# Two adapter layers on 8 cores: G turned in f32r, two operands summed by transfers, the first products in halves

## The chip, the cores and the metric

One Trainium2 chip, all 8 cores, each with one batch of the 8; no core talks to another. The metric is the device time of one execution, in microseconds, of the slowest core.

## What is computed

For each batch b, with x of 512 tokens by 2048, everything in fp32:

```python
x = x + ((x @ B0[id0[b]].T) @ A0[id0[b]].T)                    # layer 0, rank 16, 64 adapters
x = x + (x @ W.T + bias) + scale[id1[b]] * ((x @ A1[id1[b]].T) @ B1[id1[b]].T)   # layer 1, rank 16, 8 adapters
```

W is 2048 by 2048. The kernel folds both layers into one large product of the raw x with W + I (the identity is the second residual) and several rank-16 terms: with G = A0 multiplied by W + I, the low-rank part of the output is that of two factors, of which G is one.

## The kernel before

**The large product** is one level of Strassen's scheme in Winograd's form. Tokens and contraction are halved (A11, A12, A21, A22, all of x, held in `x_raw`), and W is taken in 8 strips of 2 x 128 output columns, each of four chunks (128 x 8 x 128, 512 KB): B11, B12, B21, B22. A strip takes 7 products instead of 8. Their left sides are the chunks or sums of them, T1 = B12 - B11, T2 = B22 - T1, T3, T4 = B21 - T2, and their right sides are A11, A12, A22 or sums of x, S1 = A21 + A22, S2, S3, S4. Results come together in PSUM: U1 = P1 + S2 T2 and so on; a bank is seeded with the value of another by a copy on ScalarE (`seed_u1`, `seed_u2`, `seed_u3`).

**Precision.** Each operand is split into a high part, rounded to f32r, and the rest: ScalarE casts (`round_...`, L421 to L566), VectorE subtracts (`rest`, L737). A product is 8 tiles of the contraction by 3 matmuls (high x high, high x low, low x high; `product_step`, L1042, L1044, L1046), so 24 matmuls of 256 columns, or of 272 where 16 columns of A0 ride along to give G.

**Stages.** First the early products (`EARLY`, `early(j)`, j = 0 to 15): P1 (A11 B11) of all 8 strips, whose results go to SBUF (`save_p1`), then P2 (A12 B21) of all 8, into banks seeded with P1 (`seed_p1`). Between them stand the rank-16 products z (`z_part`), the cross terms (`cross_term`, L1112) and the turns. In the first stage product 0 is worked off tile by tile as A11 comes in (`first`), and product 1 is split in two halves. Then the late products (`late(s, i)`), five for each strip, in the order of `LATE_ORDER`: T2, T1, B22, T3, T4 for VectorE and ScalarE from strip 1 on, and T2, T1, T3, B22, T4 on TensorE, written out in the last loop.

**The turn of G.** G of 128 output columns comes out as 128 x 16, in the columns 256 to 272 of a bank. `copy_g` (ScalarE, L509) or `sum_g` (VectorE, L812, for the odd tiles) copies it four times side by side, in fp32, into `gt`; `turn_g` (L1094) multiplies it with the identity in fp32, 64 x 128 out; `round_g` (L515) casts this, and `rest_g` (L820, by L737) leaves the low part in 16 of the 64 rows of `up`. Then the rank matmul (`rank_side`, L1057) adds the low-rank term, and the tile is biased, staged and stored. The term C takes the same way once (L1175).

**The order of the work** is written out by hand: each engine has a fixed sequence, and semaphores carry the rest. SP issues all loads in one queue (`load_x`, `load_raw`, `load_quad`); early chunks go round a ring of 4 raw buffers, later ones into two sets of four (`quads`, even and odd strips), and the quads of strip s + 2 are asked for once all five left sides of strip s are split (`load_quads`). The identity is added to diagonal tiles by VectorE (L763, L886) and POOL (L1031, L1036). POOL also issues three gathers at the start. VectorE makes the sums of x (`sum_s`, L836) and of W (`sum_t`, L861).

Of the kernel before, what the change touches and what calls it, by code (L numbers as in the profile page):

```python
# [5 lines left out]
P = 128  # L6
# [7 lines left out]
TOK = 512  # L14
# [26 lines left out]

H = TOK // 2
# [10 lines left out]
P2_ORDER = [4, 5, 7, 6, 0, 1, 3, 2]  # L53
# [3 lines left out]
def two_adapter_layers(  # L57
# [10 lines left out]
    with ExitStack() as ctx:  # L68
# [32 lines left out]
        gt, _ = sb("gt", [P, GROUPS, RANK])  # L101
        ident, _ = sb("ident", [P, P])
# [21 lines left out]
        ops_a12 = at("ops_a12", xa12_at, [P, 2, 2, KQ, P], F32R)  # L124
        quads1 = at("quads1", x_raw_at, [P, 4, KQ, P])
        ops_x = at("ops_x", x_raw_at + 4 * KQ * TOK, [P, 2, 2, KQ, P], F32R)

        scale = up_raw[:, DIM:DIM + 1]
# [31 lines left out]
        first_landed = sem("first_landed")  # L160
        raw_landed = [sem(f"raw_landed{i}") for i in range(RAW)]
        quad_landed = [[sem(f"quad_landed{g}_{i}") for i in range(4)] for g in range(2)]
        first_diagonal_added = sem("first_diagonal_added")
        p1_diagonal_added = sem("p1_diagonal_added")
        p2_diagonal_added = sem("p2_diagonal_added")
        w1_half_rounded = sem("w1_half_rounded")
        w1_half_ready = sem("w1_half_ready")
        quad_diagonal_added = sem("quad_diagonal_added")
        a11_rounded = sem("a11_rounded")
# [5 lines left out]
        first_rounded = sem("first_rounded")  # L175
        first_ready = sem("first_ready")
# [15 lines left out]
        c_copied = sem("c_copied")  # L192
        c_turned = sem("c_turned")
        c_rounded = sem("c_rounded")
# [6 lines left out]
        p1_seeded = sem("p1_seeded")  # L201
        gt_ready = sem("gt_ready")
        g_turned = sem("g_turned")
        g_rounded = sem("g_rounded")
# [36 lines left out]

        raws = [w_raw[:, i] for i in range(RAW - 1)] + [raw_s4]

        def early_raw(j):
            return raws[ring(j)]

        def early_slot(j):
            return w_ops[:, (j - 1) % OPS]

        def early_bank(j):  # L250
            return banks[4 + EARLY[j][1] % FIRST]

        def raw_wait(engine, j):
            engine.wait_ge(raw_landed[ring(j)], 16 * ((j - 1) // RAW + 1))
# [5 lines left out]
        SUM_ORDER = [(i, half) for i in range(4) for half in range(2)]  # L260
# [8 lines left out]
        LATE_ORDER = [[T2, T3, T4, T1, B22]] + [[T2, T1, B22, T3, T4]] * (STRIPS - 1)  # L269
# [10 lines left out]
        def late_raw(s, i):  # L280
            q = quads[s % 2]
            return (t2_raw(s), q[:, 0], q[:, 2], q[:, 1], q[:, 3])[i]

        def t2_raw(s):

            return w_raw[:, s % 2] if s else x_raw[:, 0:KQ, H:H + P]
# [17 lines left out]

        block = ctx.enter_context(nc.Block())

        @block.sync
        def _(sp):
# [6 lines left out]
            def load_raw(j):  # L315
                if j > RAW:
                    sp.wait_ge(w_ready, j - RAW)
                sp.dma_start(early_raw(j)[:], w_t[early_chunk(j)]).then_inc(raw_landed[ring(j)], 16)

# [3 lines left out]
            def load_quads(s):  # L323
                if s == 1:
                    sp.wait_ge(s_ready, 2 * (S1 + 1))
                    sp.wait_ge(t_ready, 1)
                    sp.wait_ge(t_summed, 4)
                else:
                    sp.wait_ge(t_ready, LATE * (s - 1))
                for i in range(4):  # L330
                    load_quad(s, i)

            def load_quads_2():

                for i, n in ((1, T3), (3, T4), (0, T1), (2, B22)):
                    sp.wait_ge(t_ready, late_nth(0, n) + 1)
                    load_quad(2, i)
# [20 lines left out]
            sp.dma_start(first_raw[:], w_t[early_chunk(0)]).then_inc(first_landed, 16)  # L358
# [4 lines left out]
            sp.wait_ge(gather_issued, 1)  # L363
            load_x(0, 2)
            load_x(0, 3)
            load_raw(1)
            load_raw(2)
            load_raw(3)
            load_x(1, 0)
            load_x(1, 1)  # L370
            load_raw(4)
            load_x(1, 2)
            load_x(1, 3)
# [15 lines left out]
            load_raw(11)  # L389
            sp.wait_ge(product_done, STRIPS)  # L390
# [6 lines left out]
            load_quad(0, 3)  # L397
# [20 lines left out]
        def _(act):  # L418
# [17 lines left out]
            def round_first():  # L436
                act.wait_ge(first_diagonal_added, 1)
                nc.scalar.copy(first_ops[:, 0], first_raw[:]).then_inc(first_rounded, 1)

            def round_w1_half():  # L440
                raw_wait(act, 1)
                act.wait_ge(p1_diagonal_added, 1)
                nc.scalar.copy(early_slot(1)[:, 0, 0:KQ // 2], early_raw(1)[:, 0:KQ // 2]).then_inc(w1_half_rounded, 1)

            def round_w(j):
                k = slice(KQ // 2 if j == 1 else 0, KQ)
                raw_wait(act, j)
# [39 lines left out]
            def copy_c():  # L487

                act.wait_ge(z_done[0], 1)
                nc.scalar.copy(gt[:], z_banks[0][:, H:HX].unsqueeze(1).to_broadcast([P, GROUPS, RANK])  # L490
                                      ).then_inc(c_copied, 1)

            def round_c():
                act.wait_ge(c_turned, 1)
                nc.scalar.copy(cross[:, HALF:P], turned[0:HALF, 0:HALF]).then_inc(c_rounded, 1)
# [5 lines left out]
            def copy_g(i):  # L501

                s = P2_ORDER[i]
# [3 lines left out]
                else:  # L507
                    act.wait_ge(g_turned, i)
                nc.scalar.copy(gt[:], banks[4 + s % FIRST][:, H:HX].unsqueeze(1).to_broadcast([P, GROUPS, RANK])  # L509
                                      ).then_inc(gt_ready, 1)  # L510

            def round_g(n):
                t = g_tile(n)
                act.wait_ge(g_turned, n + 1)
                nc.scalar.copy(up[0:HALF, t * P:(t + 1) * P], turned[0:HALF, G_COLS]).then_inc(g_rounded, 1)  # L515

            def stage_c11(i):
# [4 lines left out]
                nc.scalar.activation(stages[i % STAGE][:], banks[4 + s % FIRST][:, 0:H], ACT.Identity,  # L522
                                     bias=bias_sb[:, 2 * s:2 * s + 1]).then_inc(c11_staged, 1)

            def seed_p1(i):

                s = P2_ORDER[i]
                act.wait_ge(c11_staged, i - FIRST + 1)
                nc.scalar.copy(banks[4 + s][:, 0:HX], u2[:, s]).then_inc(p1_seeded, 1)

            def round_s(i, half):
                to, raw = S_OPERANDS[i]
                k = slice(half * KQ // 2, (half + 1) * KQ // 2)
                act.wait_ge(s_summed, sums_until(i, half))
# [7 lines left out]
            def round_t(s, i):  # L542
                n = late_nth(s, i)
                if i == B22:
                    act.wait_ge(quad_landed[s % 2][2], 16 * (s // 2 + 1))
                    act.wait_ge(quad_diagonal_added, 2 * (s + 1))
                else:
                    act.wait_ge(t_summed, 4 * s + (2, 1, 0, 3, 4)[i])
                if n < 2:

                    act.wait_ge(w_ready, 12)
# [16 lines left out]
            def seed_u1(s):  # L568
                if s == 0:
                    act.wait_ge(z1_ready[0], 1)  # L570
                elif s == 1:
                    act.wait_ge(c11_staged, P2_ORDER.index(0) + 1)
                else:
                    act.wait_ge(posted, 2 * (s - 2) + 1)
                nc.scalar.copy(late_banks(s)[0][:, 0:HX], u2[:, s]).then_inc(u1_seeded, 1)  # L575

            def seed_u2(s):
# [3 lines left out]
                elif s == 1:  # L581
                    act.wait_ge(c11_staged, P2_ORDER.index(1) + 1)
# [689 lines left out]
```

## Time and profile before

| | us |
|---|---|
| median of 3 runs | 209.35 (209.19 to 209.49) |
| the profiled execution | 208.39 |
| its span, slowest core (4) | 206.6 |
| spans of the 8 cores | 203.8 to 206.6 |
| TensorE busy | 199.5 (97%) |
| VectorE busy | 150.2 (73%) |
| ScalarE busy | 104.5 (51%) |
| POOL busy | 22.8 (11%) |
| moved by the DMA engines | 34.73 MB |

The span runs from the first to the last instruction of a core; the execution's own time is 1.8 us longer. Matmuls are pipelined, so the duration of one (about 0.28 us) says little, and the distance between the starts of two is what TensorE spends. An instruction's idle time before it is given with what ended it. PE is TensorE, PEld its loads of weights, DVE VectorE, ACT ScalarE, SP the queue that issues the transfers.

### The profile page before, as it was taken

How to read it: one execution, taken by the hardware profiler on the slowest of the kernel's cores; microseconds unless marked ns; L12 is line 12 of the kernel's file. 1: busy time of each engine (PE TensorE's matmuls, PEld its weight loads, DVE VectorE, ACT ScalarE, POOL GpSimd, SP SyncE). 2: the span in 40 equal slices, each digit the busy share in tenths (PEclk: the TensorE clock that was granted, in tenths of full speed). 3: DMA queues.
4: the chain of work that ended last, by engine and by line, in shares of the span. 5: the costliest groups of instructions: out<-in, count | busy, mean ns of one | idle time of the engine just before them, and what ended most of it. 6: DMA issues, size and time to landing. Idle time of an engine off the chain costs nothing.

```text
span 206.6 us, 3756 instructions; the slowest of 8 cores (203.8 to 206.6 us)
## 1 busy us (share of the span) xinstructions
PE 199.5 (97%) x1503; PEld 190.4 (92%) x1503; DVE 150.2 (73%) x176; ACT 104.5 (51%) x175; POOL 22.8 (11%) x30
## 2 busy tenths in 40 slices
PE   7959999999999999999999999999999999999994
PEld 5749999999989899999998999999999999999994
DVE  1446677879999979879797996687686686684201
ACT  2356495496739757574275453633633633633010
POOL 4020000314200000304011002020030030000000
PEclk9996999999999999999999999999999999999999
DMA  3999999939970007993085492870960860100102
GB/s 56 286 308 233 257 325 318 299 135 247 292 305 26 29 25 162 267 371 117 6 263 216 91 319 77 218 269 0 228 257 0 262 225 25 51 3 25 49 5 76
DMA packets 16465, 34.73 MB, mean 168 GB/s; under 512 B 1952, under 2 KB 10144, under 8 KB 16384
## 3 DMA queue, kind: packets, MB, share of 16 engines
q1 hardware_dynamic: 16240, 33.58, 52.9%
q0 software_dynamic: 208, 0.92, 1.7%
q8 instruction: 12, 0.20, 0.4%
q14 instruction: 5, 0.04, 0.1%
HBM read 30.29 MB, written 4.19 MB: 167 GB/s over the span
## 4 chain that ended last, share of the span: by engine, by line
PE 46%; DVE 2%; ACT 1%; issue 1%; DVEq 0%
PE bank L1042 15%; PE bank L1044 14%; PE bank L1046 14%; PE bank L1094 1%; PE bank L1057 1%; DVE w_ops L737 1%; DVE quads L861 1%; DVE w_raw L861 1%; ACT w_ops L566 1%; ACT stage L603 0%; ACT bank L575 0%; ACT ops_a L566 0%; DVEq L811 0%
## 5 line engine op out<-in xcount | busy, mean ns | idle before, releaser
L1042 PE MATMUL bank<-xa,w_ops 128*128 128x272 f32 (+1 forms) x152 | 44.6, 293 | 0.2 <-ACT bank L591 0.2
L1044 PE MATMUL bank<-xa,w_ops 128*128 128x272 f32 (+1 forms) x152 | 43.7, 288 | 0.0
L1046 PE MATMUL bank<-xa,w_ops 128*128 128x272 f32 (+1 forms) x152 | 43.7, 287 | 0.0
L1042 PE MATMUL bank<-xs,w_ops 128*128 128x272 f32 (+1 forms) x112 | 32.5, 290 | 0.4 <-ACT bank L575 0.4
L1046 PE MATMUL bank<-xs,w_ops 128*128 128x272 f32 (+1 forms) x112 | 32.0, 286 | 0.0
L1044 PE MATMUL bank<-xs,w_ops 128*128 128x272 f32 (+1 forms) x112 | 32.0, 286 | 0.0
L1042 PEld LDWEIGHTS bank<-xa,w_ops 128*128 128x128 f32 x152 | 28.8, 190 | 1.4 <-issue 0.9
L1044 PEld LDWEIGHTS bank<-xa,w_ops 128*128 128x128 f32 x152 | 29.0, 191 | 0.0
L1046 PEld LDWEIGHTS bank<-xa,w_ops 128*128 128x128 f32 x152 | 28.8, 189 | 0.0
L1036 POOL TENSOR_TENSOR quads<-quads,ident 128x128 f32<-128x128 f32 x16 | 14.7, 926 | 106.7 <-DMA quads<-w_t 106.7
L1042 PEld LDWEIGHTS bank<-xs,w_ops 128*128 128x128 f32 x112 | 21.2, 189 | 1.3 <-issue 0.7
L737 DVE TENSOR_TENSOR w_ops<-w_raw,w_ops 128x1024 fp32r<-128x1024 f32 (+1 forms) x16 | 18.5, 1164 | 5.0 <-ACT w_ops L454 3.8
L566 ACT CAST w_ops<-quads 128x1024 fp32r<-128x1024 f32 x15 | 15.8, 1051 | 12.2 <-DVE quads L861 12.2
L737 DVE TENSOR_TENSOR w_ops<-quads,w_ops 128x1024 fp32r<-128x1024 f32 x15 | 18.5, 1233 | 4.5 <-ACT w_ops L566 4.5
L1044 PEld LDWEIGHTS bank<-xs,w_ops 128*128 128x128 f32 x112 | 21.3, 190 | 0.0
L1046 PEld LDWEIGHTS bank<-xs,w_ops 128*128 128x128 f32 x112 | 21.2, 189 | 0.0
L861 DVE TENSOR_TENSOR quads<-quads 128x1024 f32<-128x1024 f32 x16 | 19.7, 1234 | 0.5 <-POOL quads L1036 0.5
L1042 PE MATMUL bank<-xs,ops_a 128*128 128x256 f32 (+1 forms) x64 | 18.5, 289 | 0.0
L1042 PE MATMUL bank<-xs,ops_x 128*128 128x256 f32 (+1 forms) x64 | 18.5, 289 | 0.0
L1046 PE MATMUL bank<-xs,ops_a 128*128 128x256 f32 (+1 forms) x64 | 18.3, 286 | 0.0
L1046 PE MATMUL bank<-xs,ops_x 128*128 128x256 f32 (+1 forms) x64 | 18.3, 286 | 0.0
L1044 PE MATMUL bank<-xs,ops_x 128*128 128x256 f32 (+1 forms) x64 | 18.3, 286 | 0.0
(130 smaller groups left out, 449.8 us busy)
## 6 DMA issues: line engine op xcount, KB each, us to landing
quads<-w_t SPq DMA_DIRECT2D x32, 512.0 KB, 8.2
w_raw<-w_t SPq DMA_DIRECT2D x12, 512.0 KB, 10.0
x_raw<-x_t SPq DMA_DIRECT2D x16, 256.0 KB, 10.4
out_t<-stage SPq DMA_DIRECT2D x32, 128.0 KB, 6.5
raw_s<-w_t SPq DMA_DIRECT2D x3, 512.0 KB, 8.6
first_raw<-w_t SPq DMA_DIRECT2D x1, 512.0 KB, 5.6
ids<-ids_in SPq DMA_DIRECT2D x1, 4.5 KB, 1.7
ids_up<-ids_in SPq DMA_DIRECT2D x1, 2.2 KB, 6.7
```

The lines of the kernel that those rows point to most:

```text
L566: nc.scalar.copy(late_slot(s, i)[:, 0], late_raw(s, i)).then_inc(t_rounded, 1)
L737: nc.vector.tensor_tensor(to, raw, hi.bitcast(F32), ALU.subtract).then_inc(done, 1)
L861: nc.vector.tensor_tensor(to, p, r, ALU.subtract).then_inc(t_summed, 1)
L1036: nc.gpsimd.tensor_tensor(at_, at_, ident[:], ALU.add).then_inc(quad_diagonal_added, 1)
L1042: nc.tensor.matmul(bank_[:, at_], op[:, 0, k], x_op[:, k, 0, at_], start=fresh and k == 0, stop=False, skip_group_check=not fresh)
L1044: nc.tensor.matmul(bank_[:, at_], op[:, 0, k], x_op[:, k, 1, at_], start=False, stop=False, skip_group_check=not fresh)
L1046: return nc.tensor.matmul(bank_[:, at_], op[:, 1, k], x_op[:, k, 0, at_], start=False, stop=stop and k == KQ - 1, skip_group_check=not fresh)
L1057: return nc.tensor.matmul(bank_[:, 0:H], up[:, t * P:(t + 1) * P], zr[:, half * H:(half + 1) * H], start=False, stop=True, skip_group_chec ...
L1094: nc.tensor.matmul(turned[0:HALF, G_COLS], gt[:].rearrange("p g r -> p (g r)"), ident[:], start=True, stop=True).then_inc(g_turned, 1)
```

## The change

Four things are changed together.

1. G is split where it lies, before it is turned: `round_g` casts it three times into `gt`, now f32r and with two slots, `rest_g` puts the low part into a fourth group, `turn_g` multiplies with an f32r identity, and `copy_g` copies the result to `up`. For the odd tiles `sum_g` takes three steps on VectorE. The same holds for C.
2. S1 is no longer summed by VectorE: A21 is loaded once more, over A11, and POOL issues a transfer that adds A22 from HBM. T4 is summed in the same way in each strip: T2, which with its sign changed lies where T4 is to be (T1 is now B12 + B11, T2 = B22 - T1, the seeds of U1 and U3 change sign), gets B21 added by a transfer that POOL issues once T2 is split. In strips 4 to 7 POOL adds the diagonal to it first. B21 is no longer loaded to a buffer of its own.
3. The first four products are done by halves of the contraction: tiles 0 to 3 of products 0 to 3, then tiles 4 to 7; they are loaded, cast and split by halves. The first part of z comes behind all four, the second part behind product 5 instead of product 4.
4. Banks and order: P2 runs in the order 4, 7, 5, 6, 0, 1, 3, 2 in other banks; the turns, rank matmuls and seeds between products 8 and 15 and in strip 0 stand in other places; from strip 1 on `seed_u1` of the next strip stands ahead of the cast of T3.

```diff
-P2_ORDER = [4, 5, 7, 6, 0, 1, 3, 2]
+P2_ORDER = [4, 7, 5, 6, 0, 1, 3, 2]
+P2_BANKS = [4, 7, 5, 6, 2, 4, 7, 5]
...
-        gt, _ = sb("gt", [P, GROUPS, RANK])
-        ident, _ = sb("ident", [P, P])
+        gt, _ = sb("gt", [P, 2, GROUPS, RANK], F32R)
+        ident_r, _ = sb("ident", [P, P], F32R)
...
+        HALVES = [(part, j) for part in range(2) for j in range(FIRST)]
...
-        LATE_ORDER = [[T2, T3, T4, T1, B22]] + [[T2, T1, B22, T3, T4]] * (STRIPS - 1)
+        LATE_ORDER = [[T2, T3, T1, T4, B22]] + [[T2, T1, B22, T3, T4]] * (STRIPS - 1)
...
@@ sync
-                for i in range(4):
+                for i in range(3):
                     load_quad(s, i)
...
+            load_half(0, 1)
+            load_half(0, 2)
+            load_x(0, 2)
+            load_half(0, 3)
+            load_x(0, 3)
+            for j in range(FIRST):
+                load_half(1, j)
...
+            sp.wait_ge(s_summed, sums_until(S3, 1))
+            sp.dma_start(a11, x_t[:, 0:KQ, H:TOK]).then_inc(s1_begun, 16)
             sp.wait_ge(product_done, STRIPS)
             load_quad(0, 0)
...
@@ scalar
+            def round_g(i):
+
                 act.wait_ge(product_done, STRIPS + i + 1)
                 if i == 0:
                     act.wait_ge(c_turned, 1)
+                elif i > 1:
+                    act.wait_ge(g_turned, i - 1)
+                nc.scalar.copy(gt_hi(i), three(p2_bank(i)[:, H:HX])).then_inc(gt_rounded, 1)
...
+            def copy_g(n):
                 t = g_tile(n)
                 act.wait_ge(g_turned, n + 1)
+                nc.scalar.copy(up[0:HALF, t * P:(t + 1) * P], turned[0:HALF, G_COLS]).then_inc(g_ready, 1)
...
+                elif i == T4:
+                    act.wait_ge(t4_summed, 16 * (s + 1))
...
                 if more:
+                    seed_u1(s + 1)
                     round_t(s + 1, T3)
-                    seed_u1(s + 1)
                     round_t(s + 1, T4)
...
@@ vector
+                nc.vector.tensor_tensor(gt_hi(n), three(b), three(p5), ALU.add).then_inc(odd_rounded, 1)
+                dve.wait_ge(odd_rounded, s + 1)
+                nc.vector.tensor_tensor(g_part[:], b, gt[:, n % 2, 1].bitcast(F32), ALU.subtract).then_inc(odd_parted, 1)
+                dve.wait_ge(odd_parted, s + 1)
+                nc.vector.tensor_tensor(gt_lo(n), g_part[:], p5, ALU.add).then_inc(gt_ready, 1)
...
-                to, p, r = ((b11, b12, b11), (t2, b22, b11), (b12, b12, b22), (b21, b21, t2))[i]
-                nc.vector.tensor_tensor(to, p, r, ALU.subtract).then_inc(t_summed, 1)
+                to, p, r, op = ((b11, b12, b11, ALU.add), (t2, b22, b11, ALU.subtract), (b12, b12, b22, ALU.subtract))[i]
+                nc.vector.tensor_tensor(to, p, r, op).then_inc(t_summed, 1)
...
@@ gpsimd
+                if s == 0:
+                    pool.wait_ge(s1_begun, 16)
+                    pool.dma_start(a11, x_t[:, KQ:KC, H:TOK], accum_op=ALU.add).then_inc(s1_summed, 16)
+                t4 = late_raw(s, T4)
+                pool.wait_ge(t_ready, late_nth(s, T2) + 1)
+                if 2 * s >= KQ:
+                    at_ = t4[:, 2 * s % KQ]
+                    nc.gpsimd.tensor_tensor(at_, at_, ident, ALU.add).then_inc(t4_diagonal_added, 1)
+                    pool.wait_ge(t4_diagonal_added, s - KQ // 2 + 1)
+                pool.dma_start(t4, w_t[quad_chunk(s, 3)], accum_op=ALU.add).then_inc(t4_summed, 16)
...
@@ tensor
-                nc.tensor.matmul(turned[0:HALF, G_COLS], gt[:].rearrange("p g r -> p (g r)"), ident[:],
-                                 start=True, stop=True).then_inc(g_turned, 1)
+                nc.tensor.matmul(turned[0:HALF, G_COLS], gt_all(n), ident_r[:], start=True, stop=True
+                                 ).then_inc(g_turned, 1)
...
-            first()
+            for part, j in HALVES:
+                first_half(part, j)
             pe.wait_ge(down_ready, 2)
             z_part(z_banks[0], xa11, 0, HX, True).then_inc(z1_begun, 1)
-            early(1, lambda: pe.wait_ge(w_ready, 1))
-            early(2)
-            early(3)
             early(4)
+            early(5)
             pe.wait_ge(a12_ready, UNITS)
             pe.wait_ge(A0_ready, 2)
             z_part(z_banks[0], xa12, KQ, HX, False).then_inc(z_done[0], 1)
-            early(5)
...
```

## Rows read from the trace of the kernel before

**Rows 1.** From the page: the span, and the busy time of the engines.

```profile
span 206.6 us, 3756 instructions; the slowest of 8 cores (203.8 to 206.6 us)
...
PE 199.5 (97%) x1503; PEld 190.4 (92%) x1503; DVE 150.2 (73%) x176; ACT 104.5 (51%) x175; POOL 22.8 (11%) x30
```

**Rows 2.** Busy time by window: window, length, then busy us and count by engine, TensorE's clock, DMA.

```profile
50.00:60.00 10.00, 10.00 (x78) 9.37 (x77) 9.93 (x10) 5.76 (x11) 2.29 (x2) 1.00 0.97 329
130.00:150.00 20.00, 20.00 (x164) 19.69 (x163) 14.71 (x18) 10.40 (x15) 1.43 (x2) 1.00 0.62 186
```

**Rows 3.** Timeline of TensorE: start us, us, line, out<-in, tile: product 5, C's turn.

```profile
34.42 0.29 PE L1042 MATMUL bank<-xa,w_ops 128*128 128x272 f32 x1
...
37.51 0.33 PE L1175 MATMUL bank<-ident,gt 128*64 128x64 f32 x2
```

**Rows 4.** Timeline of ScalarE and VectorE: cast and split of raw 5.

```profile
28.73 1.05 ACT L454 CAST w_ops<-w_raw 128x1024 fp32r<-128x1024 f32 x1
...
29.82 1.22 DVE L737 TENSOR_TENSOR w_ops<-w_raw,w_ops 128x1024 fp32r<-128x1024 f32 x1 [0.36 <-ACT w_ops L454]
```

**Rows 5.** Timeline of TensorE around the turn of strip 2's G.

```profile
127.85 0.28 PE L1046 MATMUL bank<-xs,ops_x 128*128 128x256 f32 x1
128.07 0.43 PE L1094 MATMUL bank<-ident,gt 128*64 128x128 f32 x2
...
128.66 0.29 PE L1044 MATMUL bank<-xs,w_ops 128*128 128x272 f32 x1
```

**Rows 6.** Timeline of TensorE around the first cross term.

```profile
40.76 0.29 PE L1046 MATMUL bank<-xa,w_ops 128*128 128x272 f32 x1
40.98 0.38 PE L1112 MATMUL bank<-zr,cross 64*128 64x256 f32 x1
...
41.52 0.29 PE L1044 MATMUL bank<-xa,w_ops 128*128 128x272 f32 x1
```

**Rows 7.** Timeline of TensorE at a rank matmul.

```profile
65.54 0.28 PE L1057 MATMUL bank<-zr,up 128*128 128x256 f32 x1
65.66 0.29 PE L1042 MATMUL bank<-xa,w_ops 128*128 128x272 f32 x1
```

**Rows 8.** Timeline of VectorE (splits of raw 10 and T2 of strip 0), and of TensorE there.

```profile
47.46 1.38 DVE L737 TENSOR_TENSOR w_ops<-w_raw,w_ops 128x1024 fp32r<-128x1024 f32 x1
...
66.08 1.22 DVE L737 TENSOR_TENSOR ops_s<-x_raw,ops_s 128x1024 fp32r<-128x1024 f32 x1
...
69.23 0.28 PE L1042 MATMUL bank<-xs,ops_s 128*128 128x256 f32 x1
```

**Rows 9.** Timeline of TensorE: T2 of strip 1, T4 of strip 1, T2 of strip 2.

```profile
92.88 0.28 PE L1042 MATMUL bank<-xs,ops_a 128*128 128x256 f32 x1
...
105.78 0.36 PE L1042 MATMUL bank<-xa,w_ops 128*128 128x256 f32 x1 [0.16 <-ACT bank L591]
...
109.44 0.36 PE L1042 MATMUL bank<-xs,w_ops 128*128 128x256 f32 x1 [0.44 <-ACT bank L575]
```

**Rows 10.** Timeline of VectorE and of ScalarE from T4 of strip 2 to strip 3.

```profile
112.84 1.23 DVE L737 TENSOR_TENSOR ops_x<-quads,ops_x 128x1024 fp32r<-128x1024 f32 x1 [1.11 <-ACT ops_x L566]
113.98 1.22 DVE L861 TENSOR_TENSOR quads<-quads 128x1024 f32<-128x1024 f32 x1
...
117.65 1.23 DVE L737 TENSOR_TENSOR ops_x<-w_raw,ops_x 128x1024 fp32r<-128x1024 f32 x1 [0.33 <-ACT ops_x L566]
...
116.56 1.05 ACT L566 CAST ops_x<-w_raw 128x1024 fp32r<-128x1024 f32 x1 [2.92 <-DVE w_raw L861]
...
119.69 0.38 ACT L591 COPY bank<-bank 128x256 f32<-128x256 f32 x1
```

**Rows 11.** POOL's gather issue, page group of POOL's diagonals, landing times of line 321's transfers.

```profile
3.11 1.12 POOL L1014 DMA_INDIRECT adp<-ba_in,rows  x1 [1.64 <-DVE rows L882]
...
L1036 POOL TENSOR_TENSOR quads<-quads,ident 128x128 f32<-128x128 f32 x16 | 14.7, 926 | 106.7 <-DMA quads<-w_t 106.7
...
DMA to landing us min/median/max: 4.9/8.2/12.5
```

More of the change, by code:

```diff
@@ L303, in two_adapter_layers, with gt_hi, gt_lo, gt_all @@
         G_COLS = slice(3 * P, 4 * P)
+        def gt_hi(n):
+            return gt[:, n % 2, 1:GROUPS]
+        def gt_lo(n):
+            return gt[:, n % 2, 0]
+        def gt_all(n):
+            return gt[:, n % 2].rearrange("p g r -> p (g r)")
+        def three(cols):
+            return cols.unsqueeze(1).to_broadcast([P, GROUPS - 1, RANK])
         block = ctx.enter_context(nc.Block())
@@ L533, in round_s @@
                 k = slice(half * KQ // 2, (half + 1) * KQ // 2)
-                act.wait_ge(s_summed, sums_until(i, half))
+                if i == S1:
+                    act.wait_ge(s1_summed, 16)
+                else:
+                    act.wait_ge(s_summed, sums_until(i, half))
                 if i == S4:
@@ L1058, in rank_side, with first_half @@
                                         start=False, stop=True, skip_group_check=True)
-            def first():
-                pe.wait_ge(A0_ready, 1)
-                pe.wait_ge(first_ready, 1)
-                for k in range(KQ):
-                    if k % 2 == 0:
+            def first_half(part, j):
+                if part == 0 and j == 0:
+                    pe.wait_ge(A0_ready, 1)
+                pe.wait_ge(half_ready, HALVES.index((part, j)) + 1)
+                for k in range(KQ)[half_k(part)]:
+                    if k % 2 == 0 and j == 0:
                         pe.wait_ge(a11_ready, k // 2 + 1)
-                    last = product_step(early_bank(0), first_ops, xa11, k, slice(0, HX), True, True)
-                last.then_inc(product_done, 1)
+                    last = product_step(early_bank(j), early_slot(j), xa11, k, slice(0, HX), True, True)
+                if part == 1:
+                    last.then_inc(product_done, 1)
             def early(j, between=None):
@@ L1086, in early, with turn_c @@
                     product(bank_, early_slot(j), xa12, HX, fresh=False, between=between).then_inc(product_done, 1)
+            def turn_c():
+                pe.wait_ge(gt_ready, 1)
+                nc.tensor.matmul(turned[0:HALF, 0:HALF], gt_all(0), ident_r[:, HALF:P], start=True, stop=True
+                                 ).then_inc(c_turned, 1)
             def turn_g(n):
-                pe.wait_ge(gt_ready, n + 1)
+                pe.wait_ge(gt_ready, n + 2)
                 if n:
@@ L1137, in late @@
                     pe.wait_ge(u2_seeded, s + 1)
-                    last = product(c, late_slot(s, i), xs3, fresh=False)
+                    last = product(c, late_slot(s, i), xs3, fresh=False, between=between)
                 elif i == B22:
```

448 lines of the change are left out of this document (213 added, 235 removed).

## The prediction

> **What bounds the kernel now.** I read the page's busy shares first: TensorE is busy 199.5 of 206.6 us [rows 1]. Busy time of pipelined matmuls proves little, so the windows come next: between 130 and 150 us one matmul starts every 20/164 = 0.122 us, with no gap, while VectorE has 14.7 of 20 us of work; between 50 and 60 us VectorE has 9.93 of 10 [rows 2]. So TensorE sets the end, and VectorE is the nearest second, most of all in the stage from 47 to 75 us. Then I looked for the places where TensorE's starts are further apart than 0.12 to 0.13 us. There are four kinds: the start, the 17 turns, the two cross terms, and two waits for ScalarE's seeds at 105.78 and 109.44 us.
>
> **The turns.** Around a turn of G the matmul ahead of it starts at 127.85 and the second one behind it at 128.66, 0.81 us where two spacings (0.25) would do: a turn costs 0.56 us [rows 5]. 16 turns of G and the shorter one of C (37.51 us, [rows 3], some 0.46 by the same reading) take 9.4 us off TensorE. The change leaves their number, and makes each one pass of f32r over 128 columns. What such a turn costs no row shows. From below: a rank matmul (f32r, 128x128 tile, 256 columns) is followed by the next start after 0.12 us [rows 7], so 128 columns cost at most that if nothing drains. From above: the cross term is f32r too, but of tile 64*128; there, too, the starts are apart on both sides, and it costs 41.52 - 40.76 - 0.25 = 0.51 us [rows 6]; half its columns are worth some 0.05, so 0.46. I take 0.13, as the turn then has no fp32 pass and the rank matmul is its nearest row in type and number of rows of the array; 0.46 stays as the other end and as a rival. The saving is 0.43 each.
> The Trainium skill speaks against it: TensorEngine Tiling, Key Properties, says that a change of tiling mode drains TensorE, and 128x64 is one of its modes; the trace agrees for 64*128 [rows 6]. PSUM — Partial Sum Buffer, The four PSUM rules, mentions that float32r matmuls force the full column group, by which 128x64 would be no other mode; no row here shows it. By the first the turns give 1.7 us, by the second 7.3.
>
> **The start.** The same bytes come in, cut in halves, so that TensorE can work on four products as soon as half of each is there. What it gains is read where the orders meet again: before, the sixth product starts at 34.42 after product 5 and the second part of z, and ends at the turn of C, 37.51 [rows 3]. After, it goes ahead of that part of z. Its weights are cast at 28.73 and split by 29.82 + 1.22 = 31.04 with no wait for a transfer [rows 4], and since raw 5 follows the same bytes as before, I let that stand. 24 + 16 matmuls at 0.125 end at 36.05: 1.4 us earlier. TensorE should be there in time (12 us for four products from about 11, 2 for z, 3 for product 4). Ends: 0 (the halves come too slowly, or TensorE, idle between them, falls to the lower clock) and 3.4 (raw 5 in by 27).
>
> **VectorE between 47 and 67 us** is without a gap, from 47.46 to the T2 of strip 0, ready at 66.08 + 1.22 = 67.3; TensorE takes it at 69.23 [rows 8]. The change takes one sum of S1 and one split (1.14 each, the spacing in [rows 10]) out of what goes ahead of it and leaves some 0.3 idle for the cast: ready at 65.3. TensorE, ahead by 1.4 + 0.33 (C) + 4 x 0.56 - 3 x 0.13 = 3.6, comes at 65.6. So VectorE lets it through, with nothing to spare.
>
> **Down to strip 1**: turns 4 to 7 cost 2.24 before, turns 3 to 7 cost 0.65 after: ahead by 5.2, so T2 of strip 1 starts at 92.88 [rows 9] - 5.2 = 87.7. **To the end**: 8 turns at 0.43 give 3.4. The waits at 105.78 and 109.44 (0.39 and 0.66 over a spacing, [rows 9]) go, 1.05: the first seed no longer has a late VectorE ahead of it, the second is moved ahead of T3's cast. Sum 9.7.
>
> **What stands beside.** VectorE loses 2 sums of S1, 8 sums of T4 and 16 small splits of G, and gets 8 small splits and 16 small steps in the sums of G: hidden by its idle quarter, and some 10 us lighter. ScalarE's copies keep their number. SP waits in addition for S3's second sum, ahead of its wait for product 8, so nothing queued behind it (quads, raws 12 to 15) is late; its 1 MB and POOL's 1 MB for S1 have the time from there to S1's cast, which follows strip 0's T3. POOL now issues 9 transfers, 1.1 us each by its gather [rows 11], 4 of them behind a diagonal.
>
> **The loop that the change adds.** T4 of a strip now waits for a transfer that can't be issued before T2 of that strip is split, and VectorE and ScalarE meet T4 ahead of the next strip's T2, in order. From split T2 to the next strip's split T2: POOL 1.1, the transfer X, cast 1.05, split 1.14, two sums 2.3, cast 1.05, split 1.22 [rows 10, 11] = 7.9 + X, and 0.9 more in strips 4 to 7 for POOL's diagonal (mean 0.93, [rows 11]). From the first matmul of strip 2's T2 at 109.44 [rows 9] to the last of strip 3's at 127.85 [rows 5] are 18.4 us, 23 spacings of 0.12 more than a strip; so a strip takes TensorE 15.6 us, and 15.1 with the cheaper turn. X is not in the trace. 512 KB from SP take 4.9, 8.2 and 12.5 us to land (least, median, most, [rows 11]), the longer ones as the last of four. I take 6: the transfer starts some 6 us after three others, and as many bytes in all move as before; a read of the destination may add to it. At 6 the loop (13.9, 14.8) is below 15.1. But the seed of U3 stands behind the next strip's T2, 119.69 - 116.56 = 3.1 us after its cast starts [rows 10], and T4's product needs it 12.4 us into a strip; with T2 of strip 1 split at about 88, strip 1 then waits X - 4.9 = 1.1 us and strip 2 0.3. Sum: 9.7 - 1.4 = 8.3 us.
>
> The profiled execution took 208.39 (span 206.6 and 1.8 around it), 0.96 under the median of 209.35. 8.3 less from either: 200.1, or 201.05 as a median. 0.2% (0.4 us) is what a measurement can tell from no change.
>
> **Rivals.**
> - The drain stays: turns at 0.46. Then 17 x 0.10 + 1.4 + 1.05 = 4.1 us, 205.2; TensorE is slower and the loop is covered. For it: the 64*128 row. Against it: that row differs in rows of the array, not in columns. 0.28.
> - The loop binds a little, X about 7.3. By the chain of strips 1 to 7 the last T4 product is later by 6X - 36.4 us (six loops of 7.9 + X, three diagonals, against five strips of 15.1 and 12.4): 7.4 us off 9.7, 207.0. 0.12.
> - Slower: the same loop at the median landing, X = 8.2: 12.8 us lost, 9.7 won, 212.4. It decides from X = 7.7 on. For it: the median itself, and an accumulating transfer has to read where it writes. Against: least 4.9, and transfers on an idle queue have no three others ahead. 0.12.
> - The start gives nothing: 202.5. 0.05.
> - All is taken back by VectorE or by S1's transfer landing too late: no change. 0.03.
>
> **Numbers.** The forecast has 0.40, with its own range of 199.3 (X = 5) to 203. The range of 8 in 10 takes in the drain and the lightly bound loop: 199.3 to 207.2. Faster 0.84, same 0.04, slower 0.12.
>
> **What would show it.** Right: the matmul form of the turn starts 0.12 to 0.15 us from its neighbours, product 5 ends by 36; T2 of strip 1 starts near 88; waits of TensorE for the seed of U3 in strips 1 and 2 only; strips 15.1 us apart. The drain: 0.2 us gaps on both sides of each turn. The loop: ScalarE idle ahead of T4's cast with the transfer as its releaser, in every strip, and TensorE waiting for U3's seed or for T2 in strips 3 to 7. I am wrong if the start costs time by a long stretch at the lower clock, or if the S1 transfer holds up ScalarE.

## The result and the profile after

The changed kernel took 215.09 us in the median of 4 runs against 209.42 of the kernel before on the same chip: 1.0233 of it, 95% interval 1.0153 to 1.0313. The forecast was 201.0 and reached to 207.2. Timed again later it was 1.0166 [1.0111, 1.0221]: slower, by 3.5 to 4.9 us. In some executions the cores of one die ran at a lower granted clock and took some per cent longer (224.07 here), and ratios leave such executions out.

The profiled execution took 214.84, its span on the slowest core (3) is 213.0. The page's span, busy times and chain:

```profile
span 213.0 us, 3724 instructions; the slowest of 8 cores (204.3 to 213.0 us)
...
PE 194.2 (91%) x1486; PEld 188.5 (89%) x1486; DVE 141.4 (66%) x177; ACT 103.3 (49%) x178; POOL 31.1 (15%) x39
...
DMA 31%; PE 21%; DVE 14%; ACT 12%; SPq 9%; issue 8%; POOL 3%; DVEq 0%; ACTq 0%
```

TensorE and VectorE have less to do than in [rows 1], 5.3 and 8.8 us, and the span is 6.4 longer. The chain that ended last goes through transfers for 31% of it, and through SP's issuing for 9%. Busy time by window (columns as in [rows 2]):

```profile
10.00:15.00 5.00, 2.13 (x9) 2.13 (x10) 2.20 (x5) 2.31 (x5) 0.00 (x0) 0.65 0.89 235
15.00:20.00 5.00, 5.00 (x30) 5.00 (x29) 3.09 (x6) 2.86 (x5) 0.00 (x0) 0.67 0.85 195
...
50.00:60.00 10.00, 9.44 (x76) 9.26 (x75) 8.85 (x9) 8.50 (x12) 2.87 (x3) 1.00 0.97 298
130.00:150.00 20.00, 20.00 (x166) 20.00 (x165) 12.67 (x16) 7.42 (x12) 4.16 (x4) 1.00 0.60 156
```

**The turns** came as forecast. TensorE around the turn of strip 2's G, against [rows 5]:

```profile
133.63 0.28 PE L1092 MATMUL bank<-xs,ops_x 128*128 128x256 f32 x1
133.75 0.22 PE L1144 MATMUL bank<-ident,gt 128*64 128x128 f32 x1
133.81 0.34 PE L1088 MATMUL bank<-xs,w_ops 128*128 128x272 f32 x1
133.99 0.29 PE L1090 MATMUL bank<-xs,w_ops 128*128 128x272 f32 x1
```

From 133.63 to 133.99 are 0.36 us, two spacings (0.25) and 0.11 for the turn, where it was 0.56. There is no gap on either side: between 128*128 neighbours this f32r pass on a 128*64 tile shows no drain.
By the Trainium skill (TensorEngine Tiling, Key Properties) a change of tiling mode drains TensorE; the row does not show it for this turn. The Trainium skill (PSUM — Partial Sum Buffer, The four PSUM rules) mentions that float32r matmuls force the full column group. The row fits the second, without proving that this is the reason.

**What came late.** ScalarE's cast of raw 5, the turn of C, and T2 of strips 0 and 1 (timelines of ScalarE and TensorE; [rows 4, 3, 8, 9]):

```profile
31.61 1.05 ACT L497 CAST w_ops<-w_raw 128x1024 fp32r<-128x1024 f32 x1 [2.37 <-DMA w_raw<-w_t]
```

```profile
43.28 0.24 PE L1135 MATMUL bank<-ident,gt 128*64 128x64 f32 x1 [1.02 <-DVE gt L788]
...
73.58 0.36 PE L1088 MATMUL bank<-xs,ops_s 128*128 128x256 f32 x1 [1.36 <-ACT bank L621]
...
97.14 0.36 PE L1088 MATMUL bank<-xs,ops_a 128*128 128x256 f32 x1 [1.43 <-DVE ops_a L788]
```

T2 of strip 1 was forecast for 87.7 and starts at 97.14; it was 92.88. Raw 5 is late by its transfer, T2 of strip 0 waits for its seed by ScalarE, that of strip 1 for VectorE.

The chain of waits of the same core shows what the start hangs on (start us, us, what; L434 issues the load of the bias):

```profile
10.86 10.50 DMA w_raw<-w_t
...
37.27 2.75 SPq L434
40.06 9.69 DMA w_raw<-w_t
```

The second half of chunk 1, asked for at 10.86, lands 10.50 us later. Behind it come casts and splits that release a raw buffer, then SP's loads one after the other up to 40.06, where chunk 10 is asked for. Over the 8 cores raw 5 is asked for at 18.0 before and at 21.0 after, chunk 10 at 32.6 and 38.2.

**The loop.** From strip 1 on the same chain follows the loop through T4's transfer, whose landing time is the prediction's X:

```profile
97.31 6.09 DMA quads<-w_t
104.57 1.08 issue
105.64 1.23 DVE quads L903
107.00 1.24 DVE quads L903
108.25 1.06 ACT w_ops L612
109.34 1.24 DVE w_ops L788
110.86 8.42 DMA quads<-w_t
...
126.76 7.29 DMA quads<-w_t
...
141.31 1.40 POOL quads L1080
142.99 6.33 DMA quads<-w_t
...
158.26 7.36 DMA quads<-w_t
...
174.54 8.28 DMA quads<-w_t
```

The six transfers of T4 on this core take 6.09 to 8.42 us, 7.3 in the mean; over all 8 cores the same six take 5.3 to 8.4, 6.9 in the mean. One round is 110.86 - 97.31 = 13.55 with X = 6.09, 15.90 with 8.42 and 142.99 - 126.76 = 16.23 with 7.29 and the diagonal: 7.5 + X, and 1.5 more from strip 4 on. TensorE needs 15.1. ScalarE stands ahead of T4's casts for 31 us, as forecast (its waits: for what, us, times, longest):

```profile
ACT ops_a L612 <- DMA quads<-w_t: 10.7, 2, 6.4
ACT ops_x L612 <- DMA quads<-w_t: 10.4, 2, 5.5
ACT w_ops L612 <- DMA quads<-w_t: 9.9, 3, 4.5
```

### The profile page after: what moved, and what is told of

It is laid out like the page before. It is cut to its first block, busy times and chain, and to the rows that moved or that the text cites. A ratio compares the mean times of both kernels' runs of the same rounds, so it can differ in the third digit from the quotient of the medians.

```text
span 213.0 us, 3724 instructions; the slowest of 8 cores (204.3 to 213.0 us)
## 1 busy us (share of the span) xinstructions
PE 194.2 (91%) x1486; PEld 188.5 (89%) x1486; DVE 141.4 (66%) x177; ACT 103.3 (49%) x178; POOL 31.1 (15%) x39
## 3 DMA queue, kind: packets, MB, share of 16 engines
q0 software_dynamic: 2400, 6.16, 16.5%
## 4 chain that ended last, share of the span: by engine, by line
DMA 31%; PE 21%; DVE 14%; ACT 12%; SPq 9%; issue 8%; POOL 3%; DVEq 0%; ACTq 0%
DMA quads<-w_t 21%; DMA w_raw<-w_t 9%; DVE quads L903 8%; PE bank L1088 7%; PE bank L1090 6%; PE bank L1092 6%; SPq L356 5%; ACT w_ops L612 3%; DVE w_ops L788 3%; ACT ops_a L612 2%; POOL quads L1080 2%; SPq L363 2%; ACT ops_x L612 2%; SPq L366 1%; SPq L434 1%
## 5 line engine op out<-in xcount | busy, mean ns | idle before, releaser
L903 DVE TENSOR_TENSOR quads<-quads 128x1024 f32<-128x1024 f32 x24 | 31.7, 1322 | 1.1
L788 DVE TENSOR_TENSOR w_ops<-quads,w_ops 128x1024 fp32r<-128x1024 f32 x18 | 22.1, 1237 | 12.1 <-ACT w_ops L612 12.1
L612 ACT CAST w_ops<-quads 128x1024 fp32r<-128x1024 f32 x18 | 18.8, 1054 | 22.5 <-DVE quads L903 12.6
L1088 PEld LDWEIGHTS bank<-xs,w_ops 128*128 128x128 f32 x112 | 21.2, 189 | 0.0
L788 DVE TENSOR_TENSOR w_ops<-w_raw,w_ops 128x1024 fp32r<-128x1024 f32 (+1 forms) x15 | 15.2, 1014 | 8.6 <-ACT w_ops L497 4.8
L1088 PE MATMUL bank<-xs,ops_a 128*128 128x256 f32 (+1 forms) x64 | 18.4, 288 | 1.4 <-DVE ops_a L788 1.4
L612 ACT CAST ops_x<-quads 128x1024 fp32r<-128x1024 f32 x10 | 10.4, 1049 | 19.2 <-DMA quads<-w_t 10.4
L788 DVE TENSOR_TENSOR ops_a<-quads,ops_a 128x1024 fp32r<-128x1024 f32 x10 | 12.0, 1220 | 10.6 <-ACT ops_a L612 10.6
L612 ACT CAST ops_a<-quads 128x1024 fp32r<-128x1024 f32 x10 | 10.4, 1050 | 17.8 <-DMA quads<-w_t 10.7
L788 DVE TENSOR_TENSOR ops_x<-quads,ops_x 128x1024 fp32r<-128x1024 f32 x10 | 12.0, 1221 | 9.6 <-ACT ops_x L612 9.6
L1088 PE MATMUL bank<-xs,ops_x 128*128 128x256 f32 (+1 forms) x64 | 18.4, 287 | 0.0
```

The lines of the kernel that those rows point to most:

```text
L612: nc.scalar.copy(late_slot(s, i)[:, 0], late_raw(s, i)).then_inc(t_rounded, 1)
L788: nc.vector.tensor_tensor(to, raw, hi.bitcast(F32), ALU.subtract).then_inc(done, 1)
L903: nc.vector.tensor_tensor(to, p, r, op).then_inc(t_summed, 1)
L1088: nc.tensor.matmul(bank_[:, at_], op[:, 0, k], x_op[:, k, 0, at_], start=fresh and k == 0, stop=False, skip_group_check=not fresh)
```

## The experiments

All ratios are to the kernel before, timed between the runs of the others on the same chip (its medians were 210.65, 208.56, 209.0 and 209.92 in the four groups). "T2(0)" is the start of the first matmul of strip 0's T2, "end" TensorE's last one, both means over the 8 cores of the profiled run. Intervals are at 95%. A core's granted clock was 0.92 to 1.00 of 2.4 GHz over the span in the first group and 0.97 to 1.00 in the others.

| kernel | ratio | interval | T2(0) | end |
|---|---|---|---|---|
| before | 1 | | 68.2 | 202.6 |
| after | 1.0233 | 1.0153 to 1.0313 | 71.7 | 205.6 |
| after_again | 1.0166 | 1.0111 to 1.0221 | 70.4 | 205.0 |
| e_nostart | 0.9976 | 0.9922 to 1.0029 | 68.4 | 203.8 |
| e_whole | 1.0044 | 0.9991 to 1.0097 | 70.6 | 204.3 |
| e_rows | 1.00, two runs | none | 68.9 | 204.2 |
| e_not4 | 1.01, two runs | none | 72.3 | 205.4 |
| e_turns | 0.9866 | 0.9812 to 0.9920 | 66.7 | 198.7 |
| e_nosums | 1.0073 | 1.0028 to 1.0117 | 71.2 | 203.3 |
| e_nos1 | 1.0169 | 1.0119 to 1.0220 | 71.4 | 206.2 |
| e_best | 0.9748 | 0.9714 to 0.9781 | 66.7 | 197.2 |
| e_nodiag | 1.0102 | 1.0046 to 1.0159 | 70.4 | 202.5 |
| e_nosums_whole | 1.0018 | 0.9985 to 1.0051 | 70.0 | 202.2 |
| e_halforder | 1.0227 | 1.0186 to 1.0267 | 71.9 | 206.3 |
| e_inorder | 0.9870 | 0.9839 to 0.9901 | 68.5 | 200.8 |
| e_loopplus | 1.0342 | 1.0285 to 1.0400 | 72.3 | 207.8 |
| e_best_s1 | 0.9780 | 0.9747 to 0.9814 | 67.5 | 198.5 |

### First group: one part undone

**e_nostart**, the old start in the changed kernel:

```diff
-            load_half(0, 0)
+            sp.dma_start(first_raw[:], w_t[early_chunk(0)]).then_inc(first_landed, 16)
...
-            for part, j in HALVES:
-                first_half(part, j)
+            first()
```

> The changed kernel with the old start: first four chunks loaded whole, in the old order of transfers, the old order of ScalarE and VectorE up to raw 6, first product whole. Turns, S1 and T4 stay as changed. Theory (the halved start costs 4 to 5 us and nothing behind it gives them back): 215.1 less 4.5, 210 to 211.5; first product from 10.3 to 11.2, T2 of strip 0 at 66 to 68 against 71.7. Rival (the loop through T4's transfer sets the pace of strips 1 to 7 whatever the start does, and eats the gain): T2 of strip 0 as early, but the end within 1.5 of the changed kernel, 213.5 to 215.5.

Measured 0.9976, 210.37 us, as the theory had it, and the rival's 213.5 to 215.5 is out: against the kernel before, the start is about all that the changed kernel loses. In the profiled runs T2(0) is 3.3 us earlier and the end only 1.8, but this run had the lower clock of the first group, in which the changed kernel was not timed; the second group sizes the start.

**e_whole**, whole transfers for the first four chunks, work by halves:

```diff
-                sp.dma_start(early_raw(j)[:, half_k(part)], w_t[early_chunk(j)][:, half_k(part)]
-                             ).then_inc(half_landed[HALVES.index((part, j))], 16)
+                sp.dma_start(early_raw(j)[:], w_t[early_chunk(j)]).then_inc(half_landed[j], 16)
```

> The changed kernel with its first four chunks each in one transfer (rows of 4 KB for a partition, not two times 2 KB), the products still by halves. Theory (smaller rows carry fewer bytes in the first 25 us: 208, 235, 195, 210 GB/s against 277, 279, 228, 244 of before): the rate is back at 250 or more, and the time falls by 3 to 4 to 211 to 212. Rival (the order of work by halves and of the transfers costs the start, not the rows): the rate stays near 210 or the time stays within 1 of 215.

Measured 1.0044, 211.68 us, within what the theory gave; the changed kernel's 1.0166 and 1.0233 are from other timings, and the third group has a smaller gain for the same step.

**e_rows**, the kernel before with the same four chunks in two transfers each:

```diff
+                for k in (slice(0, KQ // 2), slice(KQ // 2, KQ)) if j < FIRST else (slice(0, KQ),):
+                    sp.dma_start(early_raw(j)[:, k], w_t[early_chunk(j)][:, k]).then_inc(raw_landed[ring(j)], 16)
```

> The kernel before with its first four chunks each in two transfers of half the contraction, both waited for: the row size and four more transfers alone. Theory (rows of 2 KB are slower): the rate in 5 to 25 us falls towards 210 to 230 GB/s, first product a little later, 211.5 to 213.5. Rival (rows make no difference): 209 to 210.2.

GB/s of a core, mean over the 8, by windows of 5 us:

| | 5 to 10 | 10 to 15 | 15 to 20 | 20 to 25 |
|---|---|---|---|---|
| before | 274 | 300 | 224 | 283 |
| e_rows | 286 | 282 | 218 | 334 |
| after | 215 | 224 | 229 | 263 |
| e_whole | 290 | 267 | 340 | 165 |
| e_halforder | 295 | 206 | 225 | 275 |
| e_inorder | 294 | 290 | 303 | 285 |

My theory of the rows fell: e_rows moves as much as the kernel before, with rows of 2 KB, and its two comparable runs, 210.56 and 210.70, stand beside a mean of 210.75 of the kernel before.
The Trainium skill (Perfetto Trace Analysis, DMA Optimizations) says that batching small transfers into larger ones, 2 KB into 4 or 8 KB, can raise the throughput a lot. The transfers here are of 256 and 512 KB, and their rows cut from 4 to 2 KB show no such difference in e_rows. e_whole has the rate back up to 20 us, then 165 GB/s: something else stops the queue.

**e_not4**, T4 by VectorE again:

```diff
-                pool.dma_start(t4, w_t[quad_chunk(s, 3)], accum_op=ALU.add).then_inc(t4_summed, 16)
...
+                                (b21, b21, t2, ALU.add))[i]
```

> The changed kernel with T4 summed by VectorE again (four loads a strip, T2 in its own buffer, GpSimd adds the diagonal of B21 ahead of the sum). Start, turns and S1 stay as changed. Theory (the loop costs 3 to 8 us from T2 of strip 0 to the end, 136.4 where 128 is the work): 208 to 211, ScalarE's 31 us of waits for T4's transfer gone, strips 15.1 to 15.3 apart. Rival (ScalarE's wait is slack, and VectorE's eight sums of 1.2 us come back as waits for operands): 213.5 to 216.

Its two comparable runs, 214.47 and 212.67, are 1.013 of the kernel before and stand at the rival's 213.5 to 216, on cores at 0.92 to 0.98 of the clock, with the changed kernel not timed beside them. It settles nothing by itself; e_nosums and e_nos1 do.

### Second group: the parts put on one by one

**e_turns** is the change without its start and without both sums by transfer (the edits of e_nostart and e_not4, and S1 as here), **e_nosums** has the new start, **e_nos1** in addition T4 by transfer, and the changed kernel S1 too:

```diff
-            sp.dma_start(a11, x_t[:, 0:KQ, H:TOK]).then_inc(s1_begun, 16)
...
-                    pool.dma_start(a11, x_t[:, KQ:KC, H:TOK], accum_op=ALU.add).then_inc(s1_summed, 16)
...
+                                S1: (h11, h22, h11, ALU.add), S4: (h12, h12, h22, ALU.subtract)}[i]
```

> The turns alone: f32r turns with their split casts, the new order of the P2 products and of their turns, with the old start, S1 and T4 summed by VectorE. Theory (turns without drain save 0.4 to 0.45 us each in strips 1 to 7, where the undisturbed cores of the changed kernel without T4's transfer run 15.1 to 15.3 us a strip against 15.7, and part of it before): 4 to 6 us under the kernel before, ratio 0.972 to 0.982. Rival (VectorE's queue up to T2 of strip 1 eats all that is saved there and the casts of three groups cost it the rest): ratio 0.99 or more.

> The turns and the start by halves, S1 and T4 summed by VectorE. Theory (the halved start costs about 3.3 us at T2 of strip 0, and nothing behind it absorbs them): 3 to 5 us over the kernel with the turns alone, ratio 0.987 to 1.003. Rival (the start's delay is taken up by waits for VectorE behind it): within 1 us of the kernel with the turns alone.

> The changed kernel with S1 summed by VectorE again, T4 still by transfer. Theory (the 1 MB reload and the 11 us accumulate release S1 late, so the four quads of strip 1 are issued at 80.9 and not 76.7 and T2 of strip 1 starts 0.5 us late; and the reload takes a place in the queue ahead of the quads of strip 0): 1 to 2 us under the changed kernel. Rival (VectorE's two sums of 1.2 us cost as much as the transfer did): within 0.7 of it.

> The changed kernel itself once more, on the chip of the other three. Both theories: 1.01 to 1.03 of the kernel before, as first measured (1.023).

One after the other: 0.9866, 1.0073, 1.0169, 1.0166. Of 208.56 us, the turns give 2.8, the start takes 4.3, T4's transfer 2.0 (2.7 by the time from T2(0) to the end), S1's nothing (the rival). The turns gave less than the 4 to 6 expected; TensorE's waits in e_turns (core 3: for what, us, times, longest) name the places:

```profile
PE bank L1081 <- ACT bank L628: 1.4, 1, 1.4
PE bank L1081 <- ACT bank L612: 1.4, 1, 1.4
PE bank L1081 <- DVE ops_a L775: 1.3, 1, 1.3
```

Seeds of T4 of strip 1 and of T2 of strip 0, and VectorE's split of T2 of strip 1. Turn to turn of the odd G, strips 1 to 6, mean of the cores:

| | 1 | 2 | 3 | 4 | 5 | 6 |
|---|---|---|---|---|---|---|
| before | 16.5 | 15.6 | 15.5 | 15.6 | 15.6 | 15.5 |
| e_nosums | 16.9 | 15.1 | 15.1 | 15.1 | 15.1 | 15.1 |
| after_again | 15.6 | 16.1 | 15.4 | 15.8 | 15.8 | 16.2 |
| e_nodiag | 15.5 | 16.1 | 15.2 | 15.1 | 15.2 | 15.2 |
| e_loopplus | 17.4 | 15.8 | 15.3 | 15.7 | 15.8 | 15.9 |

### Third and fourth group: the causes

**e_best**, the three waits of e_turns by order alone:

```diff
+            seed_u1(0)
             round_t(0, T2)
             round_w(14)
             round_g(4)
             round_w(15)
-            seed_u1(0)
...
             rest_g(3)
+            sum_s(S1, 0)
             rest_t(0, T2)
             rest_w(14)
             rest_g(4)
-            sum_s(S1, 0)
...
             sum_t(1, 1)
+            sum_t(1, 2)
             rest_t(1, T2)
             rest_t(1, T1)
-            sum_t(1, 2)
```

and likewise the seed of T4 of strip 1 between the casts of T2 and T1 of strip 2.

> The kernel with the turns alone, with three of its waits taken out by order: ScalarE seeds the bank of T2 of strip 0 ahead of that operand's cast (TensorE waited 1.4 us for it at 65.2), one S1 sum fills VectorE's 1.1 us of waiting for that cast and the T3 sum of strip 1 its like before T2 of strip 1 (TensorE waited 1.55 at 88.9), and ScalarE seeds the bank of T4 of strip 1 between two casts, not behind both (1.55 at 102.7). Theory (these waits set the end): 2.5 to 4 us under the kernel with the turns alone, ratio 0.967 to 0.976. Rival (VectorE's queue is full up to 107 us, so that a wait moved turns up at the next product): within 1 us of it, 0.982 to 0.99.

0.9748: 203.84 us, 5.2 below the kernel before and the fastest of all. Its waits on core 3:

```profile
PE bank L1082 <- DVE ops_a L776: 1.3, 1, 1.3
PE bank L1082 <- DVE ops_s L776: 0.5, 1, 0.5
```

Both seeds are gone from the list; strip 1 takes 15.1 instead of 16.8. T2 of strip 1 still waits for VectorE.

**e_nodiag** (in this kernel T4's identity in strips 4 to 7 is left out of the result) and **e_loopplus** take one GpSimd step out of the loop and put one in:

```diff
-                if 2 * s >= KQ:
-                    at_ = t4[:, 2 * s % KQ]
-                    nc.gpsimd.tensor_tensor(at_, at_, ident, ALU.add).then_inc(t4_diagonal_added, 1)
```

```diff
+                if 0 < 2 * s < KQ:
+                    at_ = t4[:, 0]
+                    nc.gpsimd.affine_select(out=at_, in_=at_, compare_op=ALU.not_equal, fill=1.0, base=4 * P,
+                                            pattern=[[-1, P]], channel_multiplier=1).then_inc(late_padded, 1)
```

> The changed kernel without the identity that GpSimd adds to T4 in strips 4 to 7 (that part of the result is left out), so that the transfer is issued 1.4 to 1.7 us sooner in those strips and nothing else moves. Theory (the loop T2 rest, transfer, cast, rest, sums, T2 rest of the next strip sets the pace of these strips, 15.8 us against 15.13 where VectorE sums): each of the strips 4 to 7 shorter by up to what it lies above 15.13, in sum 1.5 to 3 us less, ratio 1.003 to 1.010. Rival (the loop has slack and the loss is the queues' or VectorE's): no change, 1.0166 within 0.3 per cent.

> The changed kernel with one more GpSimd operation on a 128x128 tile, which changes no value, ahead of T4's transfer in strips 1 to 3, as strips 4 to 7 have one (1.4 us and 0.3 behind it). Theory (the loop binds, and each us in it comes through): strips 1 to 3 become 0.3 to 1.5 us longer each, 1.5 to 4 us in sum, ratio 1.022 to 1.033. Rival (only the later strips are bound; the early ones have slack of 1.7): ratio 1.0166 within 0.3 per cent.

1.0102 and 1.0342 around 1.0166 (three groups, two chips). Without the diagonal strips 4 to 6 take 15.1 to 15.2, TensorE's own pace, and the chain of waits (slowest core, 2) leaves the loop:

```profile
109.32 7.35 DMA quads<-w_t
...
124.14 8.25 DMA quads<-w_t
...
140.90 0.36 PE bank L1083
...
205.19 0.47 ACT stage L649
```

From 140.90 on it is TensorE's. The ratio is at the theory's upper end. That answers for the later strips: the loop binds there, and the diagonal with it. The added step takes 1.15 us. Strip 1 goes from 15.6 to 17.4, but strips 2 and 3 take no more time than in after_again, where their transfers of T4 landed in 7.6 and 7.7 us, here in 6.2 and 6.6 (means of the cores). Strips 1 to 6 together gain 1.0 us, less than the theory's 1.5. The 1.0342 is no measure of the step: 1.9 us lie ahead of T2(0), which the edit doesn't touch, and the two shortest of its seven runs, 214.40 and 215.97, are 1.025 of the kernel before.

**e_nosums_whole** is e_nosums with e_whole's transfers, **e_halforder** is e_rows with the six transfers of chunks 1 to 3 in another order, and **e_inorder** is e_nosums_whole worked chunk after chunk (with the casts, the splits and the loads of x in the order that this asks for):

```diff
+            for part in range(2):
+                for j in range(1, FIRST):
+                    load_half(j, part)
```

```diff
-        HALVES = [(part, j) for part in range(2) for j in range(FIRST)]
+        HALVES = [(part, j) for j in range(FIRST) for part in range(2)]
```

> The kernel with the turns and the start by halves, no sums by transfer, with the first four chunks each in one transfer of 4 KB rows. Theory (half transfers in the order first halves, then second halves carry less: 206, 235, 195 GB/s from 5 to 20 us where whole ones carry 280, 305, 223): T2 of strip 0 back from 71.2 to 67 to 68 and 3 us less, ratio 0.990 to 0.997. Rival (the rate is a symptom; what counts is that raw buffer 1 is released, and raw 5 asked for, only after the second half of chunk 1 is cast, 20.8 against 18.8 us, and that all four products end late): the rate comes back and T2 of strip 0 stays above 69.5, ratio 1.001 to 1.007.

> The kernel before with chunk 0 in two transfers and chunks 1 to 3 in six, first halves of all three and then second halves; the work stays whole. Against the run with the same six transfers by chunk, which moved 286, 282, 218 GB/s from 5 to 20 us. Theory (a second half that doesn't follow its first half at once is slower): the rate in 5 to 20 us falls to 205 to 240 GB/s. Rival (the order of the halves is indifferent to the rate, and something else in the changed kernel holds the queue): 270 or more in 5 to 15 us. In both cases some time is lost, as chunk 1 is whole only at the fourth transfer: 1.005 to 1.02.

> The kernel with the turns and whole transfers of the first four chunks, their work still by halves, but chunk after chunk (0a 0b 1a 1b 2a 2b 3a 3b), not first halves of all four and then second halves; x parts ahead of chunk 1 as in the old start. Against the same with all first halves first (T2 of strip 0 at 70.0 on average, raw 5 asked for at 20.5, 163 GB/s from 20 to 25 us, 1.0018) and the old start (66.7, 16.7, 0.9866). Theory (chunk 1 is cast whole too late, so that its raw buffer, and with it raw 5 and all that is queued behind it on SyncE, waits while the DMA engines stand half idle): raw 5 is asked for by 18.8, T2 of strip 0 at 66.5 to 67.5, ratio 0.986 to 0.991. Rival (the halving itself costs it, by its eight more casts and rests and the gaps of TensorE between halves): T2 of strip 0 stays at 69 or later, ratio 0.998 to 1.004.

SP's queue at raw 5 (and 6), core 3, in e_turns, e_nosums and e_inorder:

```profile
17.45 2.94 SPq L357 DMA_DIRECT2D w_raw<-w_t  x2
```

```profile
20.79 0.34 SPq L362 DMA_DIRECT2D w_raw<-w_t  x1
```

```profile
17.38 3.10 SPq L362 DMA_DIRECT2D w_raw<-w_t  x2
```

Windows of e_nosums_whole on the same core:

```profile
15.00:20.00 5.00, 3.11 (x23) 2.88 (x23) 3.36 (x6) 3.85 (x7) 0.00 (x0) 1.00 0.96 330
20.00:25.00 5.00, 5.00 (x42) 5.00 (x41) 3.28 (x10) 3.24 (x7) 0.00 (x0) 1.00 0.45 134
```

On this core nothing is asked for from 12.2 to 20.5 us, the last of what was has landed by 21.2, and the DMA engines are busy 45% of the time from 20 to 25, because raw 5 uses the buffer of chunk 1, whose second half is split last but two. Over the 8 cores raw 5 is asked for at 17.6 in e_turns and e_inorder and at 21.2 in e_nosums and e_nosums_whole.

The rate comes back in e_nosums_whole and T2(0) stays at 70.0, so its theory is out and its rival holds. With chunk after chunk, work by halves costs nothing that the ratios can tell (0.9870 against 0.9866, intervals of 0.6 to 1.1 us either way), against 1.0018 with all first halves first. In its profiled run T2(0) is 1.8 later than in e_turns, 1.6 on the five cores that had the full clock from 10 to 20 us, so some cost may be left; 68.5 lies between theory and rival. Whole transfers without that order win 0.5%, which is within the intervals.

The last early chunk is asked for at 53.8 in e_turns, 58.5 in e_nosums, 57.3 in e_nosums_whole and 55.5 in e_inorder: later than in e_turns by 4.7, 3.5 and 1.7 us, and T2(0) by 4.5, 3.3 and 1.8. The start's delay reaches strip 0 through the ring of raw buffers. The edit of e_inorder moves casts, splits, products and loads of x together, so the release of one buffer isn't tested apart from the rest of the order.

In e_halforder the order of the six transfers alone takes 282 GB/s down to 206 between 10 and 15 us, and 2.3% of the time, a little more than expected; why a second half that doesn't follow its first is slower isn't settled.

**e_best_s1** puts S1's two transfers into e_best, GpSimd's ahead of the diagonals of the strips.

> The fastest kernel so far (turns, old start, three waits taken out by order, 0.9748) with S1 summed by the two transfers, GpSimd's issued ahead of the strips' diagonals. VectorE loses 2.3 us of sums ahead of T2 of strip 1, for which TensorE still waits 1.5 us. Theory (that wait is VectorE's full queue): T2 of strip 1 one us earlier, ratio 0.968 to 0.973. Rival (S1 by transfer costs as much as it saves, as it did in the changed kernel, through the later release of x and the quads of strip 1): 0.9735 to 0.978.

0.9780, the rival. T2(0) to the next odd turn takes 26.7 to 27.2 us on seven cores (29.9 on one, at a clock of 0.94 there) against 26.7 to 26.9 in e_best: 2.3 us less of VectorE ahead of T2 of strip 1 don't bring it forward. VectorE's timeline on core 3 shows where they go: ahead of the split of T2 of strip 0 it waits 1.47 us for ScalarE's cast instead of 0.46, and ahead of that of T3 1.12 us instead of not at all; the second wait is 1.1 us on all cores. So what was freed is spent in waiting for ScalarE.

## Why the prediction was wrong

- **The turns' cost: right**, 0.11 for 0.13, and no drain (chance 0.28 for it). Strips 2 to 6 are 15.1 as worked out.
- **"VectorE between 47 and 67 us ... lets it through" and the way down to strip 1: wrong.** T2 of strip 0 should come 3.6 us earlier, T2 of strip 1 5.2. Without the start's 1.4 that is 2.2 and 3.8. In e_turns, where VectorE still makes the sums, they came 1.5 and 1.4 earlier, from T2 of strip 0 to the next odd turn took 26.9 for 26.8, and strip 1 took 0.3 more. I counted VectorE's work and TensorE's lead, not ScalarE's order: the seed of T2 behind two casts (1.4) and that of strip 1's T4 behind two (1.4); and T2 of strip 1 was at VectorE's limit. I had the waits at 105.78 and 109.44 go; one stood again. Together 2.8 us by the ratios instead of 8.3 (the 9.7 less the start).
- **The start, "raw 5 follows the same bytes": the step that decided.** +1.4 forecast, -4.3 measured. Raw 5 follows also the release of chunk 1's buffer, and the halves in round robin put that 3.6 us off. I named SP's new wait and what is queued behind it, and missed the old wait, whose condition the change moves. The lowest end that I gave was 0, so no rival had a start that costs. The lower clock (0.65 and 0.67 on core 3 from 10 to 20 us) was there, but on core 3 of e_nosums, at 1.00 throughout, T2(0) is 5.0 us later than in e_turns. Of the 4.3 us about 3 lie in the order (e_inorder against e_nosums_whole); that the buffer's release alone decides is argued from the traces.
- **The loop: the mechanism was right, the terms mis-sized.** X was 6.9 in the mean of the cores (7.3 on the slowest), not 6, and the diagonal 1.5, not 0.9; the rest 7.5 for 7.9. It cost 2.0 us for 1.4 by the ratios, and 2.9 at the mean end. The terms named for 6X - 36.4 give 6X - 37.8, so that the "lightly bound" and "slower" rivals were priced 1.4 us too high. The "slower" rival had the direction right by luck: it put the whole loss down to this loop, with X above 7.7, and the start took twice as much as the loop did.
- **S1's transfers hidden: right**, they cost nothing. That VectorE, relieved of the sums, would have T2 of strip 0 ready earlier brought nothing either, in the changed kernel and in e_best_s1.

The sum of the second group: -2.8 + 4.3 + 2.0 = +3.5 us, 1.0166.

## What to carry to other kernels

When an order of work is changed, ask for each buffer in a ring when its last reader now runs, and what stands in the queue behind the load that waits for it; here that was worth more than all that the finer grain could give, and the same finer grain chunk after chunk cost nothing that the ratios can tell. A transfer put between two steps of a recurring chain is a loop: write its period beside the engine's, with the landing time seen for such transfers and every small step in it. What is saved on the bounding engine arrives only after the next wait in each stage is found; four moved lines here were worth 1.2%.

## What the runs showed that I had not expected

- An accumulating transfer of 512 KB by GpSimd takes no longer than a plain one of that size: 5.9 to 8.4 us from issue to landing on the slowest core of the changed kernel, 6.8 in the median, and SP's into the same buffers 7.3 in the median.
- Between 10 and 15 us halves of the chunks with all first ones first move 206 GB/s a core (e_halforder) and 224 (the changed kernel); the same halves in pairs 282 (e_rows).
- An f32r pass on a 128*64 tile costs 0.11 us between 128*128 neighbours, where an fp32 one cost 0.56.
